# Rebuilding the head of a two-layer graph-attention kernel: load order, matmul order, scale groups, and who makes the rows

### What does this kernel compute?

```python
h   = tanh(x @ W0 + b0)
inp = x @ W0
e   = (h @ a0)[:, 0]
mask = (adj > 0) & (sum(h, axis=1) != 0)[None, :]
w   = where(mask, exp(where(mask, e, -1e30) - rowmax), 0)
att = w / max(sum(w, axis=1), 1e-30)
x   = layernorm(x + att @ inp)
# second layer: h = x @ W1, e = h@a1[:D] + (h@a1[D:]).T, leaky relu, masked softmax, @ h, elu, layernorm
```

### What does the change do?

W0 is the first transfer of the queue that loads x; the first-layer bias and vector stay on ScalarE's queue, each with a semaphore of its own. Tanh runs once on the bias before the first hidden value is there. TensorE begins without the constants and has its scores and inputs in another order. The scales are computed in three groups, of blocks 0 to 3, 4 to 7 and 8 to 15. The rows are made by VectorE (product in f32), ScalarE (high part) and VectorE (low part); GpSimd has no more part in them.

```diff
-POOL_LOW = {5: (3,), 7: (5, 6, 7), 15: (12, 13, 14, 15)}
+SCALE_GROUPS = (0, 4, 8, 16)
+SCALE_AT = {1: 1, 6: 2}
+LARGEST_AT = {0: (4, 5), 1: (6, 7), 2: (8, 9), 3: (10,), 4: (11, 12), 5: (13,), 6: (14, 15)}
...
-        FIRST_Q, SOON_Q, EXP_Q = B // 2, B // 2 + 4, 6
+        FIRST_Q, SOON_Q, EXP_Q = 4, B // 2 + 2, 3
         def inp_bank(q):
-            return (2, 3)[q % 2]
+            return (BANK_A, 2)[q % 2]
+        scaled = (y[:].rearrange("p t d -> p (t d)"), x1T[:])
...
         def _(sp):
+            sp.dma_start(W0_sb[:], W0).then_inc(W0_landed, 16)
...
-            pe.wait_ge(weights0_landed, 16 * WEIGHTS0_DMAS)
+            pe.wait_ge(W0_landed, 16)
+            for q in range(6):
+                hidden(q)
             pe.wait_ge(consts_ready, 2)
-            for r in range(GROUPS):
-                for g in range(GROUP):
-                    hidden(r * GROUP + g)
-                if r >= 1:
-                    scores(r - 1)
-            scores(GROUPS - 1)
+            scores(0)
+            for q in range(6, 10):
+                hidden(q)
+            scores(1)
...
+            for q in range(10, 14):
+                hidden(q)
+            scores(2)
+            for q in range(14, C):
+                hidden(q)
...
             inputs(0)
+            scores(GROUPS - 1)
+            inputs(1, (0, 1))
...
         def _(act):
-            act.wait_ge(weights0_landed, 16 * WEIGHTS0_DMAS)
+            act.wait_ge(b0_landed, 16)
+            nc.scalar.activation(bound[:], b0_sb[:], ACT.Tanh)
...
+            def high(b):
+                act.wait_ge(scaled_ready, b + 1)
+                if b == B - 4:
+                    act.wait_ge(masks_ready, 2)
+                nc.scalar.activation(rows[:, b * GROUP:(b + 1) * GROUP, 0, 0:D],
+                                     scaled[b % 2].rearrange("p (t d) -> p t d", d=D), ACT.Copy).then_inc(high_ready, 1)
...
+            high(0)
+            high(1)
             for n in range(BLOCKS):
                 if n < C - SOON_Q:
                     store_inputs(SOON_Q + n)
+                if n < B - 2:
+                    high(n + 2)
                 if n < OWN * B:
                     keep_own(n)
...
-            scale_rows(slice(0, FIRST_Q))
+            def scale_inputs(b):
+                if b >= 2:
+                    dve.wait_ge(rows_ready, b - 1)
+                nc.vector.tensor_tensor(
+                    scaled[b % 2].rearrange("p (t d) -> p t d", d=D), inp[:, b * GROUP:(b + 1) * GROUP],
+                    q_w[:, b * GROUP:(b + 1) * GROUP].rearrange("p (t o) -> p t o", o=1).to_broadcast([P, GROUP, D]),
+                    ALU.mult).then_inc(scaled_ready, 1)
+
+            scale_rows(slice(*SCALE_GROUPS[0:2]))
+            scale_inputs(0)
+            scale_inputs(1)
...
             def low(b):
                 dve.wait_ge(high_ready, b + 1)
-                for t in range(GROUP):
-                    jt = b * GROUP + t
-                    last = nc.vector.scalar_tensor_tensor(out=rows[:, jt, 1, 0:D], in0=inp[:, jt], scalar=q_w[:, jt:jt + 1],
-                                                          in1=rows[:, jt, 0, 0:D], op0=ALU.mult, op1=ALU.subtract)
-                last.then_inc(rows_ready, 1)
+                nc.vector.tensor_tensor(rows[:, b * GROUP:(b + 1) * GROUP, 1, 0:D],
+                                        scaled[b % 2].rearrange("p (t d) -> p t d", d=D),
+                                        rows[:, b * GROUP:(b + 1) * GROUP, 0, 0:D], ALU.subtract).then_inc(rows_ready, 1)
...
             for n in range(BLOCKS):
                 make_mask(n)
-                if n < B and n not in low_by_pool:
+                if n < B:
                     low(n)
...
-                if n == FIRST_Q - 2:
-                    scale_rows(slice(FIRST_Q, B))
+                for q in LARGEST_AT.get(n, ()):
+                    largest_inputs(q)
+                if n in SCALE_AT:
+                    scale_rows(slice(*SCALE_GROUPS[SCALE_AT[n]:SCALE_AT[n] + 2]))
+                if n < B - 2:
+                    scale_inputs(n + 2)
...
         (in the GpSimd program)
-            for b in range(B):
-                pool.wait_ge(scale0_ready, 1 if b < FIRST_Q else 2)
-                ...
-                nc.gpsimd.tensor_tensor(rows[:, tiles, 0, 0:D], inp[:, tiles], ...
-                                        ALU.mult).then_inc(high_ready, 1)
-                for low_b in POOL_LOW.get(b, ()):
-                    ...
```

More of the change, by code:

```diff
@@ L114, in gat_kernel @@
     LAST = C - 1
[L115 to L120, removed]
     WHOLE = BLOCKS - IN_TILES
@@ L273, in gat_kernel @@
         xT_landed = [sem(f"xT_landed{q}") for q in range(C)]
-        weights0_landed = sem("weights0_landed")
+        W0_landed = sem("W0_landed")
+        b0_landed = sem("b0_landed")
+        a0_landed = sem("a0_landed")
         weights1_landed = sem("weights1_landed")
@@ L298, in gat_kernel @@
         log_done = sem("log_done")
-        scale0_ready = sem("scale0_ready")
         high_ready = sem("high_ready")
         rows_ready = sem("rows_ready")
-        rows_ready_pool = sem("rows_ready_pool")
-        pool_products = sem("pool_products")
+        scaled_ready = sem("scaled_ready")
         masks_ready = sem("masks_ready")
@@ L352, in by_piece @@
             return w.rearrange("p (r g k) -> p r g k", r=GROUPS, g=GROUP)
-        FIRST_Q, SOON_Q, EXP_Q = B // 2, B // 2 + 4, 6
+        FIRST_Q, SOON_Q, EXP_Q = 4, B // 2 + 2, 3
         def inp_bank(q):
-            return (2, 3)[q % 2]
-        WEIGHTS0_DMAS, WEIGHTS1_DMAS = 3, 3
+            return (BANK_A, 2)[q % 2]
+        scaled = (y[:].rearrange("p t d -> p (t d)"), x1T[:])
+        WEIGHTS1_DMAS = 3
         block = ctx.enter_context(nc.Block())
@@ L407, in scores, with inputs @@
                 last.then_inc(scores_ready, 1)
[L409 to L412, removed]
+            def inputs(q, tiles=range(CT)):
+                if 0 in tiles:
+                    if q == 1:
+                        pe.wait_ge(tanh_done, C - 1)
+                    if q >= 2:
+                        pe.wait_ge(inp_stored, q - 1)
+                for t in tiles:
                     last = nc.tensor.matmul(psum[:, inp_bank(q), t * P:(t + 1) * P],
@@ L415, in inputs @@
                                             start=True, stop=True, skip_group_check=True)
-                last.then_inc(inp_ready, 1)
-            pe.wait_ge(weights0_landed, 16 * WEIGHTS0_DMAS)
-            pe.wait_ge(consts_ready, 2)
-            for r in range(GROUPS):
-                for g in range(GROUP):
-                    hidden(r * GROUP + g)
-                if r >= 1:
-                    scores(r - 1)
-            scores(GROUPS - 1)
+                if CT - 1 in tiles:
+                    last.then_inc(inp_ready, 1)
+            pe.wait_ge(W0_landed, 16)
+            for q in range(6):
+                hidden(q)
+            pe.wait_ge(consts_ready, 2)
+            scores(0)
+            for q in range(6, 10):
+                hidden(q)
+            scores(1)
             pe.wait_ge(weights1_landed, 16 * WEIGHTS1_DMAS)
             nc.tensor.matmul(psum[:, 7, 0:2], W1T_sb[:], a1_sb[:], start=True, stop=True).then_inc(projections_ready, 1)
+            for q in range(10, 14):
[3 more added lines that the diff above has]
+                hidden(q)
+            pe.wait_ge(squares_ready, 1)
+            pe.wait_ge(projections_stored, 1)
+            nc.tensor.matmul(psum[:, 7, 2:3], W1_sq, ones[:, 0:1], start=True, stop=True).then_inc(projections_ready, 1)
             inputs(0)
+            scores(GROUPS - 1)
+            inputs(1, (0, 1))
             pe.wait_ge(scores_staged, 1)
@@ L434, in _ @@
             last.then_inc(scores_turned, 1)
[L435 to L438, removed]
+            inputs(1, (2, 3))
             pe.wait_ge(big_ready, 1)
             for n in range(2):
-                last = nc.tensor.transpose(psum[0:1, 6, n * P:(n + 1) * P], big[:, n:n + 1], ident[:])
+                last = nc.tensor.transpose(psum[0:1, 7, (n + 1) * P:(n + 2) * P], big[:, n:n + 1], ident[:])
             last.then_inc(big_turned, 1)
-            inputs(2)
+            inputs(2, (0, 1))
             pe.wait_ge(top_ready, 1)
             nc.tensor.matmul(psum[:, 7, 0:2], ones[0:1, :], top[:], start=True, stop=True).then_inc(top_spread, 1)
+            inputs(2, (2, 3))
             for q in range(3, SOON_Q):
@@ L477, in add_block @@
                 if c == 0:
-                    pe.wait_ge(rows_ready, lows(b)[0])
-                    if lows(b)[1]:
-                        pe.wait_ge(rows_ready_pool, lows(b)[1])
+                    pe.wait_ge(rows_ready, b + 1)
                 if n < WHOLE:
@@ L608, in _ @@
         def _(act):
-            for dst, src in ((W0_sb[:], W0), (b0_sb[:], b0.rearrange("(d o) -> d o", o=1)), (a0_sb[:], a0)):
-                act.dma_start(dst, src).then_inc(weights0_landed, 16)
```

(41 more changed lines are left out.)

### What does the profiler show before the change?

The page is one execution under the profiler, slowest core; times in us unless marked ns, Lnnn a source line. Parts: engine busy times, 40 slices in busy tenths (PEclk is TensorE's granted clock), DMA queues, the critical chain, the costliest instruction groups (busy, mean ns, idle before and its releaser), DMA issues.

```text
span 932.5 us, 24130 instructions; the slowest of 8 cores (922.0 to 932.5 us)
## 1 busy us (share of the span) xinstructions
PE 733.5 (79%) x10690; PEld 687.8 (74%) x10690; DVE 687.7 (74%) x1312; ACT 200.8 (22%) x348; POOL 281.8 (30%) x189
## 2 busy tenths in 40 slices
PE   5966997987878787887878787987878787978661
PEld 2655987877768687877877787977877786878661
DVE  0499868787777777777777777767768867766988
ACT  3526793111101110111111010101111010101123
POOL 0177114133240222323241312223231402323653
PEclk9977899999989999999999899999999899999975
DMA  8939899999999999999999999999999999999300
GB/s 256 335 123 299 244 339 341 335 331 328 324 331 315 331 326 338 331 329 341 328 339 323 341 313 336 323 331 337 323 335 325 335 315 341 330 335 329 111 1 23
DMA packets 44376, 279.11 MB, mean 299 GB/s; under 512 B 5232, under 2 KB 6640, under 8 KB 11760
## 3 DMA queue, kind: packets, MB, share of 16 engines
q1 hardware_dynamic: 43408, 277.37, 89.6%
q10 hardware_dynamic: 864, 0.20, 0.1%
HBM read 277.02 MB, written 0.52 MB: 298 GB/s over the span
## 4 chain that ended last, share of the span: by engine, by line
DMA 37%; PE 30%; DVE 27%; issue 4%; ACT 1%; DVEq 0%; ACTq 0%
DMA raw<-adj 36%; PE psum L465 19%; DVE masks L846 12%; PE psum L544 6%; DVE late L983 3%; DVE y L885 2%; PE psum L398 2%; DVE stats L860 2%; PE psum L509 2%; DVE rows L853 1%; PE psum L502 1%; DVE raw L967 1%; ACT own L644 1%; DMA a_sb<-a 1%; PE psum L413 1%
## 5 line engine op out<-in xcount | busy, mean ns | idle before, releaser
L465 PE MATMUL psum<-rows,masks 128*128 128x129 f16 x8192 | 543.0, 226 | 156.1 <-DVE masks L846 136.7
L465 PEld LDWEIGHTS psum<-rows,masks 128*128 128x128 bf16 x8192 | 508.1, 101 | 182.1 <-DVE masks L846 158.4
L846 DVE TENSOR_SCALAR masks<-raw,wg 128x2048 bf16<-128x2048 int32 (+1 forms) x250 | 336.2, 1352 | 129.2 <-DMA raw<-adj 116.7
L1110 POOL TENSOR_TENSOR late<-own,late 128x512 bf16<-128x512 fp8e4 x112 | 179.3, 1606 | 515.6 <-DVE late L967 515.6
L544 PE MATMUL psum<-late 128*128 128x129 f16 x1792 | 124.4, 222 | 0.1
L544 PEld LDWEIGHTS psum<-late 128*128 128x128 bf16 x1792 | 111.9, 99 | 1.0 <-issue 0.2
L967 DVE SCALAR_TENSOR_TENSOR late<-es_bc,neg_ed,own 128x512 bf16<-128x512 f32 x112 | 84.1, 751 | 0.1
L983 DVE SCALAR_TENSOR_TENSOR late<-late,factors,psum 128x387 f32<-128x387 f32 (+1 forms) x120 | 49.8, 477 | 36.3 <-PE psum L544 36.3
L644 ACT ACTIVATE own<-masks 128x2048 fp8e4<-128x2048 bf16 x32 | 59.5, 1904 | 15.9 <-DVE masks L846 15.9
L655 ACT ACTIVATE staged<-psum 128x258 f32<-128x258 f32 x32 | 12.2, 386 | 170.6 <-PE psum L465 170.6
L661 ACT ACTIVATE std<-var 128x4 f32<-128x4 f32 x18 | 3.7, 205 | 175.8 <-DVE var L865 175.8
(11 more groups left out here) (127 smaller groups left out, 465.2 us busy)
## 6 DMA issues: line engine op xcount, KB each, us to landing
raw<-adj SPq DMA_DIRECT2D x242, 1024.0 KB, 10.8
late<-adj SPq DMA_DIRECT2D x10, 1024.0 KB, 13.1
own<-xT SPq DMA_DIRECT2D x16, 256.0 KB, 9.9
x_in<-x SPq DMA_DIRECT2D x16, 256.0 KB, 10.9
raw<-adj SPq DMA_DIRECT2D x8, 256.0 KB, 6.1
masks<-adj SPq DMA_DIRECT2D x1, 1024.0 KB, 13.1
rows<-adj SPq DMA_DIRECT2D x1, 1024.0 KB, 15.4
out<-masks SPq DMA_DIRECT2D x1, 256.0 KB, 2.3
```

Of the source, the lines that this page charges most:

```text
L465: last = nc.tensor.matmul(psum[:, sum_bank(c, half), pair * DE:pair * DE + DW], mask[:, t * CW + i * P:t * CW + (i + 1) * P], rows[:, b * ...
L846: nc.vector.tensor_scalar(masks[:, n % MASKS, part], raw_block(n)[:, part], 0.0, mask_w[:, b:b + 1], ALU.is_gt, ALU.mult).then_inc(masks_r ...
L1110: nc.gpsimd.tensor_tensor(mask1(c, s, 1), own[:, half, c * CT + t], mask1(c, s, 0), ALU.subtract).then_inc(mask_d_ready, 1)
```

### How fast was the old version?

| what | value |
|---|---|
| median of three runs | 933.11 us |
| the profiled execution | 934.33 us, its span 932.5 us |
| cores' spans | 922.0 to 932.5 us, granted clocks 0.933 to 0.941 |
| DMA engines' busy share, 170 to 857 us | 0.99 |
| first hidden matmul | at 9.43 us |
| ScalarE, store of one piece of inputs, 128x512 | 0.60 us |
| VectorE, reduction of one piece, 128x512 | 0.69 us alone, 1.27 us for two |
| VectorE, scale computation of the first eight blocks | 42.19 to 44.83 us |
| shift ready / exponential of the weights begins | 36.1 us / 39.09 us |
| mask of block 2 ends, transfer of block 10 is issued | 59.4 us |
| longest wait of the DMA queue for a mask | 35.8 us |

### What happened to the run time?

Change in run time: -1.6%.

The changed kernel takes 919.28 us (median of four runs, 915.92 to 921.54) beside 933.43 us of the kernel before (median of four runs): a ratio of 0.9842, 95% interval 0.9820 to 0.9864, or 14.15 us less. Timed once more in another session it took 913.20 us beside 929.21 us: 0.9811, interval 0.9785 to 0.9836, or 16.0 us less.

A forecast was written before the change was run, and what follows sets the result against it. The prediction took the adjacency stream to bound the kernel: about 20 us lost in the head, less 6 us of remaining gaps, gives 14 us gained, carried to the end. It forecast 919.0 us, range 914 to 925.

The forecast's parts named there:

- The adjacency stream sets the end, and only time in which it stands can be saved: From 170 to 857 us the DMA engines are 0.99 busy; the head can save only time in which the stream stands.
- Before the change the stream loses about 20 us in the head: Windows from 50, 60 and 90 us lose 9.4 + 4.4 + 4.5 = 18.3 us, with some 1.5 us more around them.
- The first matmul 4.5 us earlier: Start of the head: the first matmul no longer waits for small loads arriving near 8.8 us, estimated 4.5 us earlier.
- One group of four instead of eight puts the scales earlier once more: Scales in the head: with two earlier stores, a four-block group lets mask 0 start at about 38 us, not 44.86.
- Low part in two cheap passes, masks of 1.3 us, mask 2 at 49 us: VectorE in the head: two passes of about 0.65 us, masks 1.3 us, mask 2 ending near 49 instead of 59.4 us.
- Remaining gaps of 6 us: The adjacency stream's remaining gaps after the change, summed as 2 + 0.6 + 0.7 + 2.9 = 6 us.
- 14 us reach the end: Gain of 20 - 6 = 14 us in the stream, carried to the end as the stream stays the limit.
- The way to the other side: ScalarE and a low TensorE clock pace the first blocks: First 16 blocks paced above 6 us each, about 936 us; chance 0.02 of slower by over 0.2%.

### Why was the prediction right?

The forecast was 919.0 us, the measurement 919.28 us. The main cause is shown: VectorE no longer shares the head with GpSimd, so its masks free the ring for the stream of the adjacency sooner. With the rows alone made as before, on GpSimd and VectorE, the kernel took 0.9944 of the time before instead of 0.9811, and with GpSimd merely kept busy by 32 passes that nobody needs, as many as the kernel before had in its head, it took 1.0008. That the last figure is so near 1 is chance, since those passes lie elsewhere than the old ones. What the change keeps with the rows made as before, 0.56 of 1.89 per cent, comes from the rest of the new head; which part of it brings that was not separated. Point by point:

- **The adjacency stream sets the end, and only time in which it stands can be saved.** Right. The DMA engines stay 0.99 busy from 170 us on, until the stream ends, in both kernels. Between two variants of the changed kernel timed side by side, one with two scale groups and one with useless work on GpSimd, the lateness of the masks (the largest end of mask k less 3.1 us for each block since block 2) grew by 20.6 us and the mean core span by 19.2 us in the profiled executions, by 20.6 us over all. Six useless reductions ahead of the first mask, 4.3 us of work, added 3.1 us to the time.
- **Before the change the stream loses about 20 us in the head.** Right in size. On the slowest core it lost 19.9 us from 40 to 110 us, 18.3 of them in its windows from 50, 60 and 90 us; the mean of the cores is 18.7 us. Over the profiled cores mask 11 was the latest one, at a lateness of 69.4 us; the change brought the lateness to 52.8 us, now at mask 7.
- **The first matmul 4.5 us earlier.** Too much: 5.72 us instead of 9.43 us is 3.7 us earlier on the slowest cores, and the mean of the cores went from 8.55 to 5.22 us, 3.3 us. Putting those loads back made the masks 2.0 us later, but the time, 0.9803 of the kernel before against 0.9811 with the new loads, shows no difference.
- **One group of four instead of eight puts the scales earlier once more.** True of mask 0 and worth nothing. With two groups of eight, mask 0 began 4.0 us later and mask 2 ended 0.8 us earlier (means over the cores), with a time of 0.9778 of the kernel before. The first two blocks lie in places that are used once, so nothing waits for masks 0 and 1; the work that had stood between them had only moved ahead.
- **Low part in two cheap passes, masks of 1.3 us, mask 2 at 49 us.** Right: 0.69 us a pass, 1.28 us a mask, mask 2 at 49.15 us on the slowest core. The two blocks ahead of it were put at 3.8 and 6.0 us of VectorE and took 4.4 and 5.5, two misses that cancel. Behind it a block took 3.0 to 3.6 us (3.2 to 3.8 forecast), and the one with the third scale group 5.6 us (6 forecast).
- **Remaining gaps of 6 us.** This is the term that was mis-sized. The stream lost 2.8 us from 40 to 80 us on the slowest core, and 3.3 us (1.7 to 5.0) from 40 to 110 us as the mean of the cores. The forecast added up gaps at single blocks, with 2 us for a first restart and 4.2 us behind it. From mask 2 to mask 7 the lateness grew by 3.3 us (49.5 to 52.8, means over the cores), and behind mask 7, at 2.5 us a mask, it fell. That only the worst lateness counts, and not the sum of the gaps, fits these figures; no run tested the first restart by itself.
- **14 us reach the end.** The stream gained 20 - 2.8 = 17 us on the slowest cores, 18.7 - 3.3 = 15.4 us as the mean of all. The time fell by 14.15 us in the first session and by 16.0 us in the second. The mean core span fell by 16.8 us over all executions of the second session; in the first it went from 927.5 us (one execution) to 909.8 us (four), 17.8 us. So it is in part luck that the total came out to 0.3 us: the stream's gain was put too low, by 3 us on the slowest cores, and in the first session the slowest core's median kept about as much less than the cores' mean. Why it did was not tested.
- **The way to the other side: ScalarE and a low TensorE clock pace the first blocks.** It did not come. VectorE waited for ScalarE once in the head, 0.71 us, and TensorE's granted clock, 0.50 to 0.68 (0.50 is the lower of its levels of 1.2 and 2.4 GHz) in the windows from 50, 60 and 90 us before, was 0.96 to 1.00 in the same windows after, on the slowest core, and 0.83 to 1.00 over all cores.

How GpSimd slows VectorE is shown by what was slowed. Beside GpSimd a mask took 2,057 instead of 1,279 ns, a pass with two SBUF inputs 1,522 instead of 684 ns, and a 128x4 instruction up to 0.89 instead of 0.17 us, while a reduction with one input stayed at 672 ns. The Trainium skill, "SBUF — State Buffer", section "Who interferes with whom", says that VectorE and GpSimd share a pair of SBUF ports as an exclusive lock that is held for a whole instruction, that VectorE needs it in its two-port modes and, against a GpSimd instruction that reads SBUF, with two SBUF inputs, and that a reduction never contends. The trace agrees in what was slowed: masks, copies and passes with two SBUF inputs were, the reductions were not. Most of the slowed instructions lost 0.70 to 0.84 us each, whatever their length, but some of the same kinds lost 0.24 us or nothing; which of them pays was not worked out. All GpSimd passes were of 128x512, so how the loss follows their length is not shown. The old low part, four short instructions a block, lost about 0.78 us on each: 4.26 us beside GpSimd against 1.13 us without.

### What carries over to other kernels?

Find the first thing that waits for a buffer's release, and measure every earlier step by when it lets that one go: work moved from one side of the first mask to the other was worth nothing, and between two variants of one session the lateness of the releases against the stream's rate was carried to the cores' spans nearly one for one (19.2 to 20.6 us for 20.6). Beside a busy GpSimd, count VectorE's instructions and not their elements. One input alone does not spare an instruction: the masks have one large input and lost 0.78 us each, the reductions lost nothing. What this change did was to take GpSimd out of the head, give the high parts to ScalarE and make each low part in one long pass instead of four short ones, measured only together. Here 32 useless passes on GpSimd took back the whole gain of the change.

### What was not expected of the hardware?

- The cost of GpSimd beside VectorE hardly depends on the length of VectorE's instruction where it strikes: +0.70 us on 128x4, +0.84 us on 128x512 with two inputs, +0.78 us on 128x2048. It does not strike every one: in a chain of eight short dependent instructions five lost 0.65 to 0.9 us, the reduction among them nothing, and two others nothing either (0.17 and 0.18 us). With 32 GpSimd passes of 1.04 to 1.90 us each, the computation of the second group's scales, from its first instruction to the end of the last, took 5.4 us (49.17 to 54.54) instead of the 1.7 us (45.51 to 47.22) without.
- The kernel before showed a granted clock of 0.50 to 0.69 in 10 us windows of its head from 50 to 100 us (but for the one from 70 us, 0.99) while TensorE waited for VectorE; no experiment separated the clock from the waits, but the worst-late mask followed a stretch in which VectorE was 10.00 of 10.00 us busy, so TensorE was not what it waited for.
